# A recommendation tower on one core: first and last tile in another order, and some gathered rows fetched by SyncE

## The chip, the cores and the metric

One NeuronCore of a Trainium2 chip. The engines meant below are PE (TensorE), DVE (VectorE), ACT (ScalarE), POOL (GpSimd) and SP (SyncE). The metric is the device time of one execution in microseconds; the median of three runs before is 549.97 us (549.01 to 550.38).

## The reference

A batch of 2048 samples has 27 feature ids each. Each id picks a row of 128 floats from its feature's table (1000 to 125000 rows). Per sample, all pairs of the 27 rows give 351 inner products. The 27 x 128 embedding values, the 351 products and 16 dense values are multiplied by `W_top1` (3823 x 512), with bias and relu, then by `W_top2` (512 x 256), with bias and relu, then by `W_top3` (256 x 1):

```python
e = jnp.stack([tbl_f[ids[:, f]] for f in range(27)], axis=1)       # 2048 x 27 x 128
interactions = jnp.einsum('bfd,bgd->bfg', e, e)                    # upper triangle: 351
h = concat([e.reshape(B, -1), interactions[triu], dense_ctx], 1)   # 2048 x 3823
y = relu(relu(h @ W_top1 + b_top1) @ W_top2 + b_top2) @ W_top3
```

## The kernel before

The batch is cut into 16 tiles of 128 samples. Of the 27 features 26 are gathered (`GATHERED`): POOL issues one indirect DMA per feature and tile (line 291), which reads 128 ids from `ids_sb` and fetches 128 rows of 512 bytes into `rows[:, f, :]`, one buffer per feature. One feature (`PICKED`) has its whole table in SBUF; its rows come from a product of one-hot matrices `hot` (built by DVE, line 407) with the table, for two tiles at a time (`pick_rows`).

The 26 features are handled in seven chunks (`SIZES`, 4, 4, 4, 4, 4, 3, 3). For each chunk PE waits for its gathers and transposes the rows into one of two PSUM banks `trans` (line 546); ACT rounds them to the high half `emb_hi` (line 332), DVE subtracts that to get the low half `emb_lo` (line 445) and copies the transposed rows to `embT` (line 436). PE then multiplies each feature three times (high by high weight, high by low weight, low by high weight: lines 550, 551, 554) into the accumulator `acc` of the tile. POOL may gather a chunk for the next tile as soon as PE has transposed the same chunk of this one (semaphore `transposed`).

When all of `embT` of a tile is there, PE computes the pair products per sample into `gram` in four bursts (`BURSTS`, line 617), DVE brings them into rows (`products_by_sample`, line 455) and into `extra` (`extras`), PE transposes `extra` (line 633) and multiplies it (`multiply_extras`), which ends the tile's first layer. ACT applies relu (line 346), PE transposes the hidden values (line 655), ACT and DVE split them into halves (lines 352 and 480), PE multiplies the second layer into `misc` (`second_layer`), and DVE adds the bias, applies relu and reduces with `w3` (`last_layers`, lines 490 and 492). These late stages of a tile run between the chunks of the following tile.

The order on each engine is written out by hand: `step(tile, prev, n)` of each engine, run for n = 0 to 16, with `prev` the tile before. The last call, with no tile, is the tail. In tile 0 the weights arrive in 16 pairs of blocks (SP, `load_weights`) and are split into halves by ACT and DVE (`split_weights`); the PSUM banks `misc`, `acc[1]` and `gram` hold high halves meanwhile, and DVE then clears `gram` (line 528) before PE writes products into it. SP's queue holds all plain loads, seven loads of pick ids that each wait for DVE, and the store of the result.

Of the kernel before, what the change touches and what calls it, by code (L numbers as in the profile page):

```python
# [13 lines left out]
P = 128  # L14
# [13 lines left out]
SIZES = [4, 4, 4, 4, 4, 3, 3]  # L28
# [24 lines left out]
BURSTS = 4  # L53
# [43 lines left out]
def weights_after(q):  # L97

    return range(2 * q + 2, min(2 * q + 4, W_PAIRS))


def hots_in(tile, q):

    if tile.t == 0:
        return {3: [(0, 0)], 4: [(0, 1)], 5: [(0, 2), (0, 3)]}.get(q, [])
    return [(tile.pair + 1, q - 1)] if tile.parity == 1 and 1 <= q <= HOTS and tile.t + 1 < TILES else []
# [7 lines left out]
def build(nc, ids, pick_ids, dense, tables, picked_tables, weights, b2, w3, out):  # L114
    with ExitStack() as ctx:
# [39 lines left out]
        pick_ids_sb = [sb(f"pick_ids_sb{k}", [P, PAIR], I32) for k in range(len(PICKED))]  # L155
# [22 lines left out]

        w_loaded = [sem(f"w_loaded{j}") for j in range(W_PAIRS)]
        small_loaded = sem("small_loaded")  # L180
        first_ids_loaded = sem("first_ids_loaded")
        ids_loaded = sem("ids_loaded")
        pick_ids_loaded = [sem(f"pick_ids_loaded{k}") for k in range(len(PICKED))]
# [16 lines left out]
        gram_cleared = sem("gram_cleared")  # L200
# [3 lines left out]
        rows_free = sem("rows_free")  # L204
# [23 lines left out]
        def _(sp):  # L228
            def load_pick_ids(pair, k):
                if pair >= 1:  # L230

                    sp.wait_ge(hot_ready, ((pair - 1) * HOTS + (k + 1) * TABLE_HOTS) * HOT_BLOCKS)
                sp.dma_start(pick_ids_sb[k][:, :], pick_ids[pair, k].partition_broadcast(P)
                             ).then_inc(pick_ids_loaded[k], 16)
# [8 lines left out]
            def load_table(k):  # L243
                load_pick_ids(0, k)
# [23 lines left out]
        def _(pool):  # L268
# [8 lines left out]
            def step(tile, prev, n):  # L277
# [6 lines left out]
                for q, features in enumerate(CHUNKS):  # L284
# [3 lines left out]

                    pool.sem_inc(rows_free, 1)
                    for f in features:  # L290
# [9 lines left out]
        def _(act):  # L300
            def split_weights(j):
                act.wait_ge(w_loaded[j], 16)
                if j >= 2:

                    act.wait_ge(w_lo_ready, 2 * j - 2)
                for k, bank in enumerate(high[j % 2]):
                    nc.scalar.copy(bank.bitcast(F32R), w_raw[:, 2 * j + k, :]).then_inc(w_high_ready, 1)
# [6 lines left out]
            def pick_halves_hi(pair):  # L314
                act.wait_ge(hot_used, (pair + 1) * HOTS)
# [38 lines left out]
            def step(tile, prev, n):  # L354
# [5 lines left out]
                for q in range(NQ):  # L360
# [15 lines left out]
        def _(dve):  # L376
# [5 lines left out]
            def split_weights(j):  # L382
                dve.wait_ge(w_hi_ready, j + 1)
                for k, bank in enumerate(high[j % 2]):
                    dve.wait_ge(w_high_ready, 2 * j + k + 1)
                    nc.vector.tensor_tensor(w_lo[:, 2 * j + k, :], w_raw[:, 2 * j + k, :], bank,
# [7 lines left out]
            def make_hot(pair, g):  # L394
# [5 lines left out]
                if part == 0:  # L400
                    dve.wait_ge(pick_ids_loaded[k], 16 * (pair + 1))
# [3 lines left out]
                for b in range(HOT_BLOCKS):  # L405
                    row = part * HOT_BLOCKS + b
                    nc.vector.tensor_scalar(hot[g % 2][:, b, :], pick_ids_sb[k][:, :], row_number[:, row:row + 1],  # L407
# [7 lines left out]
            def pick_raw(tile):  # L415
                if tile.parity == 1:
# [66 lines left out]
            def last_layers(prev, n):  # L483
# [6 lines left out]
                nc.vector.tensor_tensor(h2[:, :], misc[:, :H2], b2_sb[:, :], ALU.add).then_inc(h2_ready, 1)  # L490
# [5 lines left out]
            def step(tile, prev, n):  # L496

                before = {2: extras_lo, 4: h1_lo, 6: last_layers}
# [3 lines left out]
                for q in range(NQ):  # L502
                    if prev is not None and q in before:
                        before[q](prev, n)
                    if tile is not None:
                        if q == NQ - 1:
                            embedding_raw(tile, q, n)
                        embedding_lo(tile, q)
                    if prev is not None and q == 0:
                        products_by_sample(prev, n)  # L510
                        extras(prev, n)
                    if tile is not None:
                        if q < NQ - 1:
                            embedding_raw(tile, q, n)
                        if picks_taken_after(tile, q):
                            pick_halves_lo(tile.pair)
                            pick_raw(tile)
                        if tile.parity == 1 and q == 0:
                            pick_raw(tile)
                    if n == 0:  # L520
# [4 lines left out]
                        if q == NQ - 1:  # L525

                            dve.wait_ge(w_lo_ready, W_BLOCKS)
# [223 lines left out]
```

## Time and profile before

| what | value |
| --- | --- |
| median of three runs | 549.97 us (549.01 to 550.38) |
| the profiled execution | 548.5 us |
| its span, first to last instruction | 546.6 us |
| PE busy | 503.9 us (92%) |
| POOL busy | 395.0 us (72%) |
| DVE busy | 247.8 us (45%) |
| ACT busy | 121.4 us (22%) |
| mean granted TensorE clock | 0.991 |

Busy times come from one profiled execution. A matmul's recorded time overlaps that of the next one, as matmuls are pipelined. A busy share is a mean over the whole span; the rows in order of time, further down, show the start, one steady tile and the tail apart. "x416" is a count of instructions, and the bracket at the end of a row is the idle time of that engine just before, with what ended it.

### The profile page before, as it was taken

The page shows a single profiled execution, that of the slowest core. Times are in us where ns is not written, and L with a number is a line of the kernel's source. Part 1 is how long each engine was busy: PE and PEld are TensorE (multiplying, and loading weights), DVE is VectorE, ACT ScalarE, POOL GpSimd, SP SyncE. Part 2 cuts the span into 40 slices and gives each one's busy share as a digit, 9 for nine tenths or more (in the row PEclk, how much of TensorE's full clock was granted, in tenths as well). Part 3 has the DMA queues.
Part 4 walks back from the last instruction along what each step waited for, and adds up shares of the span by engine and source line. Part 5 has one row for each costly group of instructions (what it writes and reads, how often), then busy time and mean ns, then how long its engine had stood idle before and what let it go on. Part 6 is the DMA issues. An engine that isn't in the chain of part 4 may idle for free.

```text
span 546.6 us, 14497 instructions
## 1 busy us (share of the span) xinstructions
PE 503.9 (92%) x6384; PEld 406.1 (74%) x6384; DVE 247.8 (45%) x492; ACT 121.4 (22%) x218; POOL 395.0 (72%) x423
## 2 busy tenths in 40 slices
PE   0683999999999999999999999999999999999886
PEld 0463787878878787787878788787878778777774
DVE  2686442626453452635344263545425264433433
ACT  4894111202111120211112120211112021111201
POOL 6777777777777777777777777777777777777720
PEclk9997999999999999999999999999999999999999
DMA  7784222221222222222222222222222112222200
GB/s 270 257 249 135 55 62 57 54 54 52 61 57 53 55 54 64 55 54 55 61 55 54 55 54 64 55 53 56 61 56 55 53 53 54 55 54 55 54 25 2
DMA packets 17838, 38.78 MB, mean 71 GB/s; under 512 B 7409, under 2 KB 8945, under 8 KB 17777
## 3 DMA queue, kind: packets, MB, share of 16 engines
q0 software_dynamic: 13312, 27.29, 19.1%
q1 hardware_dynamic: 4464, 10.58, 6.0%
q8 instruction: 50, 0.82, 0.6%
q14 instruction: 12, 0.09, 0.1%
HBM read 37.83 MB, written 0.01 MB: 69 GB/s over the span
## 4 chain that ended last, share of the span: by engine, by line
PE 58%; POOL 23%; issue 9%; ACT 4%; DVE 3%; DMA 2%; POOLq 0%; ACTq 0%; DVEq 0%
POOL rows L291 23%; PE acc L550 15%; PE acc L554 13%; PE acc L551 13%; PE gram L617 5%; PE trans L546 5%; DMA rows<-table,ids_sb 2%; DVE emb_lo L445 1%; PE misc L550 1%; PE misc L554 1%; PE misc L551 1%; ACT emb_hi L332 1%; ACT w_hi L308 1%; PE picks L569 1%; PE misc L655 1%
## 5 line engine op out<-in xcount | busy, mean ns | idle before, releaser
L291 POOL DMA_INDIRECT rows<-table,ids_sb x416 | 394.2, 948 | 128.3 <-issue 124.0
L550 PE MATMUL acc<-w_hi,emb_hi 128*128 128x512 f32 x416 | 175.5, 422 | 2.5 <-DVE emb_lo L445 2.2
L554 PE MATMUL acc<-w_hi,emb_lo 128*128 128x512 f32 x416 | 165.4, 398 | 0.0
L551 PE MATMUL acc<-w_lo,emb_hi 128*128 128x512 f32 x416 | 165.0, 397 | 0.0
L445 DVE TENSOR_TENSOR emb_lo<-trans,emb_hi 128x512 fp32r<-128x512 f32 (+1 forms) x112 | 72.8, 650 | 197.3 <-ACT emb_hi L332 190.8
L332 ACT CAST emb_hi<-trans 128x512 fp32r<-128x512 f32 (+1 forms) x112 | 62.2, 556 | 250.9 <-PE trans L546 166.9
L550 PEld LDWEIGHTS acc<-w_hi,emb_hi 128*128 128x128 f32 x416 | 79.1, 190 | 20.2 <-issue 4.8
L554 PEld LDWEIGHTS acc<-w_hi,emb_lo 128*128 128x128 f32 x416 | 78.7, 189 | 19.4
L551 PEld LDWEIGHTS acc<-w_lo,emb_hi 128*128 128x128 f32 x416 | 79.0, 190 | 14.1
L546 PE MATMUL trans<-ident,rows 128*128 128x128 f32 x416 | 67.1, 281 | 22.1 <-DMA rows<-table,ids_sb 21.9
L436 DVE COPY embT<-trans 128x512 f32<-128x512 f32 (+1 forms) x112 | 72.1, 644 | 0.0
L546 PEld LDWEIGHTS trans<-ident,rows 128*128 128x128 f32 x416 | 47.6, 142 | 30.4 <-DMA rows<-table,ids_sb 14.8
L617 PEld LDWEIGHTS gram<-embT 128*27 128x27 f32 x4096 | 44.2, 105 | 31.9 <-issue 27.8
L617 PE MATMUL gram<-embT 128*27 128x27 f32 x4096 | 53.7, 193 | 9.7 <-DVE gram L528 7.0
L455 DVE STREAM_TRANSPOSE prod<-gram 128x864 f32<-128x864 f32 x16 | 30.9, 1934 | 4.1 <-PE gram L617 4.0
L490 DVE TENSOR_TENSOR h<-misc,b_sb 128x256 f32<-128x256 f32 x16 | 6.8, 424 | 45.7 <-PE misc L554 45.7
L346 ACT ACTIVATE prod<-acc 128x512 f32<-128x512 f32 x16 | 9.6, 597 | 71.8 <-PE acc L554 71.8
L480 DVE TENSOR_TENSOR second_lo<-misc,second_hi 128x512 fp32r<-128x512 f32 x16 | 11.1, 691 | 31.8 <-ACT second_hi L352 31.8
L407 DVE TENSOR_SCALAR hot<-pick_ids_sb,row_number 128x256 fp32r<-128x256 int32 x64 | 19.7, 351 | 0.0
L550 PE MATMUL acc<-w_hi,second_hi 128*128 128x512 f32 x48 | 19.2, 399 | 0.6 <-ACT second_hi L339 0.6
L569 PE MATMUL picks<-hot,table_hi 128*128 128x256 f32 x64 | 16.7, 283 | 3.1 <-DVE hot L407 3.1
L551 PE MATMUL acc<-w_lo,second_hi 128*128 128x512 f32 x48 | 19.1, 397 | 0.0
(54 smaller groups left out, 337.9 us busy)
## 6 DMA issues: line engine op xcount, KB each, us to landing
w_raw<-weights SPq DMA_DIRECT2D x16, 512.0 KB, 4.8
rows<-table,ids_sb POOLq DMA_INDIRECT x416, 2.5
pick_ids_sb<-pick_ids SPq DMA_DIRECT2D x8, 128.0 KB, 3.2
table_raw<-table SPq DMA_DIRECT2D x1, 512.0 KB, 6.9
ids_sb<-ids SPq DMA_DIRECT2D x1, 195.0 KB, 2.5
b_sb<-b SPq DMA_DIRECT2D x1, 128.0 KB, 5.1
w_sb<-w SPq DMA_DIRECT2D x1, 128.0 KB, 5.7
dense_sb<-dense SPq DMA_DIRECT2D x1, 128.0 KB, 5.8
```

The lines of the kernel that those rows point to most:

```text
L291: nc.gpsimd.indirect_dma_start(rows[:, f, :], None, tables[f], bass.IndirectOffsetOnAxis(ap=ids_sb[:, tile.t * GATHERS + f:tile.t * GATHER ...
L332: nc.scalar.copy(emb_hi[b][:, :width], trans[b][:, :width]).then_inc(hi_ready, 1)
L407: nc.vector.tensor_scalar(hot[g % 2][:, b, :], pick_ids_sb[k][:, :], row_number[:, row:row + 1], None, ALU.is_equal).then_inc(hot_ready, 1)
L436: nc.vector.tensor_copy(embT[:, :, f0:f0 + count], trans[b][:, :count * P].rearrange("d (f s) -> d s f", f=count)).then_inc(raw_ready, 1)
L445: nc.vector.tensor_tensor(emb_lo[b][:, :width], trans[b][:, :width], emb_hi[b][:, :width].bitcast(F32), ALU.subtract).then_inc(lo_ready, 1)
L455: nc.vector.transpose(prod[:, :].rearrange("p (f g) -> p g f", g=FEATURES), gram[:, :, 0:FEATURES].rearrange("p s g -> p g s")).then_inc(p ...
L546: last = nc.tensor.transpose(trans[tile.bank(q)][:, a * P:(a + 1) * P], rows[:, f, :], ident[:, :])
L550: nc.tensor.matmul(into, hi, weight_hi, start=first, stop=False)
L551: nc.tensor.matmul(into, hi, weight_lo, start=False, stop=False)
L554: return nc.tensor.matmul(into, lo, weight_hi, start=False, stop=final)
L569: nc.tensor.matmul(into, table_hi[k][:, row, :], hot[g % 2][:, b, :], start=row == 0, stop=False)
L617: last = nc.tensor.matmul(gram[BLOCK32 * c:BLOCK32 * c + FEATURES, s, 0:FEATURES], e, e, start=True, stop=True)
```

## The change

The chunks become 4, 4, 4, 4, 4, 4, 2 features. Two of the sixteen weight pairs (`LATE` = 14 on) are split during tile 1 instead of tile 0, without the detour over PSUM. `gram` is no longer cleared. The products come in two bursts. Between two tiles PE now runs burst 0, the last chunk's matmuls, the next tile's first transposes, the pick matmuls, burst 1, the second transposes. In the last tile the pick matmuls run ahead of the last transposes, half of chunk 5 is multiplied ahead of the products and half behind them, and the second layer, written to the idle bank `trans[0]`, begins when the high halves are there. The second layer of all other tiles runs after chunk 3 rather than chunk 4, and DVE's `last_layers` behind the last chunk's `embedding_lo`. The pick ids of all later pairs come as one load.

Beside this, POOL leaves out the last gathered feature (`SIDE`) in tiles 5, 9 and 13. SP fetches its rows instead: it reads sixteen ids at once from SBUF into registers and issues one DMA of one row for each, 128 per tile, into `side_rows`. From the second of these tiles on it waits until PE has transposed the previous contents. PE transposes `side_rows` in place of `rows[:, SIDE, :]` in those tiles.

```diff
-SIZES = [4, 4, 4, 4, 4, 3, 3]
+SIZES = [4, 4, 4, 4, 4, 4, 2]
-BURSTS = 4
+LATE = W_PAIRS - 2
+BURSTS = 2
+SIDE_TILES = [5, 9, 13]
+SIDE = GATHERS - 1
+SIDE_IDS_AT_ONCE = 16
 def weights_after(q):
-    return range(2 * q + 2, min(2 * q + 4, W_PAIRS))
+    return {NQ - 2: [LATE - 2], NQ - 1: [LATE - 1]}.get(q, range(2 * q + 2, 2 * q + 4))
+def late_weights_after(n, q):
+    return {(1, 1): [LATE], (1, 2): [LATE + 1]}.get((n, q), [])
...
+def gathers_of(t, q):
+    return [f for f in CHUNKS[q] if not (f == SIDE and t in SIDE_TILES)]
...
         (SP)
-            for pair in range(1, TILES // 2):
-                for k in range(len(PICKED)):
-                    load_pick_ids(pair, k)
+            def fetch_side_rows(i):
+                if i >= 1:
+                    sp.wait_ge(transposed, tile_of(SIDE_TILES[i - 1]).chunks(NQ - 1))
+                for at in range(0, P, SIDE_IDS_AT_ONCE):
+                    numbers = side_ids_sb[0:1, i * P + at:i * P + at + SIDE_IDS_AT_ONCE]
+                    loads, found = nc.values_load_multi_w_load_instructions(
+                        numbers, engines=[mybir.EngineType.SP], min_val=0, max_val=tables[SIDE].shape[0] - 1)
+                    for p, row in enumerate(found):
+                        sp.dma_start(side_rows[at + p:at + p + 1, :], tables[SIDE][bass.ds(row, 1), :]
+                                     ).then_inc(side_loaded[i], 16)
+            for k in range(len(PICKED)):
+                load_pick_ids(1, TILES // 2, k)
+            sp.dma_start(side_ids_sb[:, :], side_ids[:, :]).then_inc(side_ids_loaded, 16)
+            sp.wait_ge(side_ids_loaded, 16)
+            for i in range(len(SIDE_TILES)):
+                fetch_side_rows(i)
         (POOL)
-                    pool.sem_inc(rows_free, 1)
-                    for f in features:
+                    for f in gathers_of(tile.t, q):
         (DVE)
-                            dve.wait_ge(w_lo_ready, W_BLOCKS)
-                            nc.vector.memset(gram[:, :, :], 0.0).then_inc(gram_cleared, 1)
+                    for j in late_weights_after(n, q):
+                        split_weights(j)
         (PE)
+                fetched = q == NQ - 1 and tile.t in SIDE_TILES
+                if fetched:
+                    pe.wait_ge(side_loaded[SIDE_TILES.index(tile.t)], 16 * P)
...
+                    of = side_rows[:, :] if fetched and f == SIDE else rows[:, f, :]
...
+            def between_tiles(tile, prev, n):
+                products(prev, n, 0)
+                multiply_rows(prev, NQ - 1, n - 1)
+                transpose_rows(tile, 0, n)
+                multiply_picks(prev, n)
+                products(prev, n, 1)
+                transpose_rows(tile, 1, n)
+            def after_the_last(prev, n):
+                products(prev, n, 0)
+                products(prev, n, 1)
+                multiply_rows(prev, NQ - 2, n - 1, first=2)
+                multiply_rows(prev, NQ - 1, n - 1)
+                transpose_extras(prev, n)
+                multiply_extras(prev, n)
+                transpose_h1(prev, n)
+                second_layer(prev, n)
...
-                after = {0: transpose_extras, 1: multiply_extras, 2: transpose_h1, 4: second_layer}
+                after = {0: transpose_extras, 1: multiply_extras, 2: transpose_h1, 3: second_layer}
                 for q in range(NQ - 1):
+                    if n == TILES - 1 and q == NQ - 2:
+                        multiply_rows(tile, q, n, end=2)
+                    else:
                         multiply_rows(tile, q, n)
...
+                    if n == TILES - 1 and q + 2 == NQ - 1:
+                        multiply_picks(tile, TILES)
+                    if q + 2 < NQ:
                         transpose_rows(tile, q + 2, n)
```

## Rows read from the trace of the kernel before

**Rows 1.** The page's part 1: busy time, share of the span, instructions.

```profile
PE 503.9 (92%) x6384; PEld 406.1 (74%) x6384; DVE 247.8 (45%) x492; ACT 121.4 (22%) x218; POOL 395.0 (72%) x423
```

**Rows 2.** The page's part 5: busy, mean ns of one, idle before and its releaser.

```profile
L291 POOL DMA_INDIRECT rows<-table,ids_sb x416 | 394.2, 948 | 128.3 <-issue 124.0
```

**Rows 3.** POOL in order of time: start us, us; the first gather and number 414.

```profile
3.41 1.10 POOL L291 DMA_INDIRECT rows<-table,ids_sb  x1 [1.85 <-DMA ids_sb<-ids]
...
520.67 0.94 POOL L291 DMA_INDIRECT rows<-table,ids_sb  x1 [0.30 <-issue]
```

**Rows 4.** The chain that ended last: start, us; one gather, issue to landing.

```profile
519.42 2.47 DMA rows<-table,ids_sb
```

**Rows 5.** PE in order of time: first transposes of tile 1 and of tile 9.

```profile
60.23 0.66 PE L546 MATMUL trans<-ident,rows 128*128 128x128 f32 x4
...
311.26 0.63 PE L546 MATMUL trans<-ident,rows 128*128 128x128 f32 x4
```

**Rows 6.** Waits of PE from 46 us on: us in total, times, longest.

```profile
PE trans L546 <- DMA rows<-table,ids_sb: 3.4, 7, 0.9
```

**Rows 7.** Busy by stretch (x instructions): PE, PEld, DVE, ACT, POOL; PEclk, DMA share, GB/s.

```profile
46.00:57.00 11.00, 3.96 (x74) 3.16 (x73) 4.68 (x8) 4.69 (x8) 8.43 (x9) 0.53 0.26 68
...
62.40:95.00 32.60, 32.25 (x410) 26.29 (x408) 15.33 (x33) 5.56 (x11) 24.67 (x27) 1.00 0.22 58
```

**Rows 8.** All engines in order of time: the end of tile 0.

```profile
47.28 0.40 DVE L419 COPY embT<-picks 128x128 f32<-128x128 f32 x1
...
52.29 0.91 DVE L528 MEMSET gram<- 128x1024 f32 x1 [0.29 <-DVE w_lo L386]
...
53.35 0.97 PE L617 MATMUL gram<-embT 128*27 128x27 f32 x64 [7.04 <-DVE gram L528]
```

**Rows 9.** PE in order of time: the tail.

```profile
526.54 0.49 PE L546 MATMUL trans<-ident,rows 128*128 128x128 f32 x3
528.16 1.27 PE L617 MATMUL gram<-embT 128*27 128x27 f32 x128 [1.13 <-DVE embT L436]
529.36 0.50 PE L550 MATMUL acc<-w_hi,emb_hi 128*128 128x512 f32 x1
...
531.65 1.53 PE L617 MATMUL gram<-embT 128*27 128x27 f32 x128
533.11 0.50 PE L550 MATMUL acc<-w_hi,emb_hi 128*128 128x512 f32 x1
...
536.02 0.49 PE L633 MATMUL misc<-ident,extra 128*128 128x128 f32 x3
...
542.18 0.39 PE L550 MATMUL misc<-w_hi,second_hi 128*128 128x256 f32 x1 [1.40 <-DVE second_lo L480]
```

**Rows 10.** DVE in order of time: the tail.

```profile
527.55 0.55 DVE L436 COPY embT<-trans 128x384 f32<-128x384 f32 x1
...
533.23 1.93 DVE L455 STREAM_TRANSPOSE prod<-gram 128x864 f32<-128x864 f32 x1 [4.03 <-PE gram L617]
...
535.45 0.17 DVE L469 COPY extra<-prod 128x13 f32<-128x13 f32 x1
```

**Rows 11.** ACT in order of time: the high half of the last hidden values.

```profile
540.81 0.58 ACT L352 CAST second_hi<-misc 128x512 fp32r<-128x512 f32 x1 [0.75 <-PE misc L655]
```

**Rows 12.** DMA issues up to 44 us: count, KB each, median us to landing.

```profile
DMA packets 4061, 11.41 MB, mean 259 GB/s; under 512 B 934, under 2 KB 1418, under 8 KB 4060
...
w_raw<-weights SPq DMA_DIRECT2D x16, 512.0 KB, 4.8
rows<-table,ids_sb POOLq DMA_INDIRECT x33, 3.9
...
pick_ids_sb<-pick_ids SPq DMA_DIRECT2D x1, 128.0 KB, 5.7
...
ids_sb<-ids SPq DMA_DIRECT2D x1, 13.0 KB, 1.7
```

**Rows 13.** SP's queue in order of time: start us, us; three plain loads.

```profile
39.07 0.43 SPq L254 DMA_DIRECT2D b_sb<-b  x1
39.55 0.50 SPq L255 DMA_DIRECT2D w_sb<-w  x1
40.10 0.43 SPq L257 DMA_DIRECT2D dense_sb<-dense  x1
```

More of the change, by code:

```diff
@@ L111, in picks_taken_after, with gathers_until, build @@
     return tile.parity == 0 and q == (NQ - 1 if tile.t == 0 else 1)
-def build(nc, ids, pick_ids, dense, tables, picked_tables, weights, b2, w3, out):
+def gathers_of(t, q):
+    return [f for f in CHUNKS[q] if not (f == SIDE and t in SIDE_TILES)]
+def gathers_until(t, q):
+    return sum(len(gathers_of(u, q)) for u in range(t + 1))
+def build(nc, ids, pick_ids, side_ids, dense, tables, picked_tables, weights, b2, w3, out):
     with ExitStack() as ctx:
@@ L228, in _, with load_pick_ids @@
         def _(sp):
[L229 to L233, printed above, removed]
+            def load_pick_ids(first, end, k):
+                sp.dma_start(pick_ids_sb[k][:, first:end, :], pick_ids[k, first:end].partition_broadcast(P)
                              ).then_inc(pick_ids_loaded[k], 16)
@@ L302, in split_weights @@
                 act.wait_ge(w_loaded[j], 16)
[L303 to L307, printed above, removed]
+                if j < LATE:
+                    if j >= 2:
+                        act.wait_ge(w_lo_ready, 2 * (j - 1 if j == LATE - 1 else j - 2) + 2)
+                    for k, bank in enumerate(high_of(j)):
+                        nc.scalar.copy(bank.bitcast(F32R), w_raw[:, 2 * j + k, :]).then_inc(w_high_ready, 1)
                 nc.scalar.copy(w_hi[:, 2 * j:2 * j + 2, :], w_raw[:, 2 * j:2 * j + 2, :]).then_inc(w_hi_ready, 1)
@@ L496, in step @@
             def step(tile, prev, n):
-                before = {2: extras_lo, 4: h1_lo, 6: last_layers}
+                before = {2: extras_lo, 4: h1_lo}
                 if n == 0:
@@ L507, in step @@
                             embedding_raw(tile, q, n)
+                            if picks_taken_after(tile, q):
+                                pick_raw(tile)
                         embedding_lo(tile, q)
+                    if prev is not None and q == NQ - 1:
+                        last_layers(prev, n)
                     if prev is not None and q == 0:
@@ L545, in transpose_rows @@
                 for a, f in enumerate(CHUNKS[q]):
-                    last = nc.tensor.transpose(trans[tile.bank(q)][:, a * P:(a + 1) * P], rows[:, f, :], ident[:, :])
+                    of = side_rows[:, :] if fetched and f == SIDE else rows[:, f, :]
+                    last = nc.tensor.transpose(trans[tile.bank(q)][:, a * P:(a + 1) * P], of, ident[:, :])
                 last.then_inc(transposed, 1)
@@ L583, in multiply_picks, with multiply_rows @@
                 last.then_inc(pick_multiplied, 1)
-            def multiply_rows(tile, q, n):
+            def multiply_rows(tile, q, n, first=0, end=CHUNK):
                 if n == 0:
@@ L596, in multiply_rows @@
                 pe.wait_ge(lo_ready, tile.chunks(q))
-                for a, f in enumerate(CHUNKS[q]):
+                for a, f in list(enumerate(CHUNKS[q]))[first:end]:
                     part = slice(a * P, (a + 1) * P)
@@ L601, in multiply_rows @@
                     last = lo_pass(acc[tile.parity][:, :], emb_lo[tile.bank(q)][:, part], w_hi[:, f, :], False)
-                last.then_inc(multiplied, 1)
+                if end >= len(CHUNKS[q]):
+                    last.then_inc(multiplied, 1)
             def products(prev, n, burst):
@@ L686, in step @@
-                if tile is not None:
+                    after_the_last(prev, n)
+                    return
+                if prev is None:
                     transpose_rows(tile, 0, n)
-                if tile is not None and prev is not None:
-                    products(prev, n, 3)
-                if tile is not None:
                     transpose_rows(tile, 1, n)
-                after = {0: transpose_extras, 1: multiply_extras, 2: transpose_h1, 4: second_layer}
+                else:
+                    between_tiles(tile, prev, n)
@@ L700, in step @@
                     if prev is not None and q in after:
                         after[q](prev, n)
-                    if tile is not None and q + 2 < NQ:
+                    if n == TILES - 1 and q + 2 == NQ - 1:
+                        multiply_picks(tile, TILES)
+                    if q + 2 < NQ:
                         transpose_rows(tile, q + 2, n)
@@ L745 @@
     out = nc.dram_tensor("out", (P, TILES), F32, kind="ExternalOutput").ap()
-    build(nc, ap["ids"], ap["pick_ids"], ap["dense"], [ap[f"table{f}"] for f in GATHERED],
+    build(nc, ap["ids"], ap["pick_ids"], ap["side_ids"], ap["dense"], [ap[f"table{f}"] for f in GATHERED],
           [ap[f"table{f}"] for f in PICKED], ap["weights"],
```

83 lines of the change are left out of this document (43 added, 40 removed).

## The prediction

> **What bounds the kernel now.** I read the shares of the engines first, then POOL's own times, PE's waits, and the two ends of the span in order of time. PE is busy 92% of the span [rows 1], which looks like the bound, but a matmul's modelled end overlaps the next one's start, so that share does not decide. POOL's row does: 416 gathers of 0.948 us with 128.3 us of idle in front of them, 124.0 of it plain issue [rows 2], so POOL waits for almost nothing and simply issues. From the first gather at 3.41 to number 414 at 520.67 there are 413 steps [rows 3], 517.26/413 = 1.2524 us per gather and 26 x 1.2524 = 32.56 per tile. A late gather lands 2.47 us after its start [rows 4].
>
> PE walks nearly as slowly. Its first transposes of tile 1 and of tile 9 start at 60.23 and 311.26 [rows 5], 251.03/8 = 31.38 us per tile without waiting. After 46 us it waits for gathered rows 7 times, 3.4 us in all [rows 6]. So two chains run side by side: POOL's and, 3.4 us shorter, PE's. At the start PE lost its place: it stands 7.04 us in front of the first products, for DVE's clear of `gram`, and in 46 to 57 us the granted clock is 0.53 of full, against 1.00 later [rows 7, 8]. After the last transposes at 526.54 there are 20 us of tail, in which POOL has nothing to do [rows 9].
>
> **The three gathers.** POOL issues 413 instead of 416: 3 x 1.2524 = 3.76 us. The last chunk is now 2 features and the one before it 4, so the last gather of chunk 5 stays tile 15's 24th; it starts at 520.67 - 3.76 = 516.91 and lands at 519.4. The removed `sem_inc` per chunk I cost at nothing: it stands inside the same 1.25.
>
> **The first tile.** Gone are the clear, and two of sixteen weight pairs move into tile 1. The products then wait for chunk 6 in `embT` and the pick copy, which in the old order ended at 47.28 + 0.40 = 47.7 [rows 8]; so PE starts them 5.6 us earlier or more, and without 7 us of idle the stretch at 0.53 should go too (of 11 us at half speed PE was busy in 3.96 [rows 7], so about 2 us). PE's chain would reach the last transposes at 526.54 - 3.4 - 7.6 = 515.5. That lead is not time saved: POOL decides. It is cover. The two late pairs cost ACT one pass each and DVE two subtractions each in tile 1; PE's lead and 1.2 us per tile (32.56 - 31.38) hide them. With the cover gone PE's chain is at 523.1, still no later than what POOL allows below.
>
> **The end.** At 519.4 PE transposes chunk 5 (four transposes are at most 0.66 [rows 5]; they overlap what follows, I take 0.4). Then chunk 4 and the picks, 15 matmuls; 12 take 533.11 to 536.02 = 2.91 [rows 9], so 3.6: chunk 6 is transposed at 523.4 (its rows landed at 521.9). Half of chunk 5, 6 matmuls, 1.45: 524.85; under it DVE copies chunk 6 to `embT` (three features were 0.55 [rows 10]; `last_layers`, which stood ahead, now comes behind). The products go as two bursts without matmuls between: the old pairs took 528.16 to 529.36 and 531.65 to DVE's start at 533.23, 1.2 + 1.5 = 2.7 [rows 9, 10]: 527.55. Twelve matmuls are left, to 530.45; meanwhile DVE needs 533.23 to 535.62, 2.4 us, for the extras [rows 10]: 529.95, just hidden. So the extras are transposed at 530.45 instead of 536.02, 5.57 earlier. The last layer starts on the high halves, ready at 540.81 + 0.58 = 541.39, rather than at 542.18 [rows 9, 11]: 0.73 after a semaphore's step. Sum: 5.57 + 0.73 = 6.3 us.
>
> **SyncE's rows.** This is the part that no row of before shows. SP now issues 128 DMAs of one row for each of tiles 5, 9 and 13, each with registers read from SBUF and a computed address. PE's transposes of chunk 6 wait for all 128; behind them on PE stand the rest of the tile and everything after, and ACT and DVE wait for PE. POOL does not: it has the next tile's chunks 0 to 5, 24 gathers, to go on with. SP itself waits until the tile before has left `side_rows`; behind that stand only the later rows and the store of `out`.
>
> The time allowed: from tile 5's chunk 6 to tile 9's POOL issues 4 x 26 - 1 = 103 gathers, 129.0 us; less 0.3 for the transposes and 1.7 for the last row's landing (the small ids load [rows 12]) leaves 127, or 0.99 us per row. The price per row: a plain DMA of SP is 39.07 to 40.10 for two steps, 0.515 [rows 13]; that is the low end. The high end is POOL's 1.25, the one row where the issuing engine works out addresses. Between them I add up: 0.515; a read of sixteen ids, taken as one round trip like the 1.7 us load, 0.11 per id; register and bounds instructions, between 0 and the 0.30 that POOL spends between two gathers [rows 2], say 0.2. That is 0.83 us, nearer to SP's own row, since DMA and engine are the same. A fetch takes 128 x 0.83 = 106 us of 127, and 0.93 with all of the 0.30. The first fetch has more room: from about 47 us (SP's last plain load is at 40.10, then the ids) to tile 5's chunk 6, whose 24th gather starts at 3.41 + 153 x 1.2524 = 195.0, lands 2.47 later and has 3.7 us of PE's work behind it, so about 201.
>
> No row here shows a register load. The Trainium skill, in "Runtime: NRT & Kernel Launch", section "Instruction fetch mechanics", puts one at about 200 ns per register even in bulk; by that (an estimate) sixteen cost 3.2 us, 0.2 per id, the row 0.92 and the slack of a fetch 9 us instead of 21. The Trainium skill, in "DMA: Bandwidth & Descriptors", section "Latency and other measured facts", gives a floor of about 600 ns that unrolling spreads out; by that it is 0.04 and the row 0.76. Both leave the forecast as it is; the first makes the rival below likelier.
>
> The pick ids now come as one load for seven pairs, seven times the 128 KB; 512 KB of weights took 4.8 us [rows 12], so below 10 us from about 41, and the first use is in tile 1, after 60 in the old order. `second_layer` one chunk earlier and ACT's wait for the pick copy (0.40 us on DVE) lie under matmuls.
>
> So the profiled execution goes from 548.5 (span 546.6 and 1.9 around it) to 542.2. The median shown is 549.97, 1.5 above; taken from it: 543.7.
>
> **Rivals.**
> A. SP is too slow. Over 0.99 us a row PE stands at tile 9 for s = 128r - 127, and the third fetch, begun s late, makes it 2s at tile 13; in the last two tiles PE wins back 2 x 1.18 = 2.3. At r = 1.10, midway between my sum with its upper terms and POOL's 1.25, s = 13.8 and the loss 25.3: 569. At 1.05: 556. At 1.026 it eats the whole gain. At 1.25 the first fetch is late as well and the time about 615. For it: no row shows what a read, a bounds check and an address take on SP, and the room is only 0.16 us per row (0.99 - 0.83); against it: with every upper term of my sum the row is still 0.93. Chance 0.31.
> B. The tail gives nothing: the DVE chain from gram to the extras is not covered (0.5 us of slack), or PE reaches tile 15 late. Then 3.76 us remain: 546.2. Against it: each cover is a row of the same length as now. Chance 0.05.
> C. SP's DMAs slow POOL's gathers. It would take 0.015 us per gather, 1.2%, to lose it all: 550. Against it: in the first 44 us, with SP's loads at 259 GB/s, gathers land after 3.9 instead of 2.5 us [rows 12], but 33 of them still issue on the same 1.25 grid. Chance 0.04.
>
> **Numbers.** My forecast has 0.60: 543.7, by itself 541.5 to 546. In A, r from 0.99 to 1.02 is still a gain (0.03), to 1.03 no change (0.02), above it slower (0.26); B is faster; C no change 0.03, slower 0.01. A difference under 0.3% (1.6 us) can't be told from none here. Faster 0.60 + 0.03 + 0.05 = 0.68, same 0.05, slower 0.27. The low end is the forecast's own; the high end goes to r = 1.07 (s = 10, 2s - 2.3 = 17.7: 561.4, rounded up to 562) and leaves out some 0.18 above it.
>
> **What would show it.** SP's DMAs for one fetch within 127 us, about 0.83 apart; no wait of PE for SP's queue at tiles 5, 9, 13. POOL's last gather near 519.4 + 0.95. PE's wait for `gram` gone and the clock at 1.00 after 20 us; PE then waiting about 1 us per tile for gathers. The extras' transposes about 7 us after chunk 6's, against 9.5 now. I am wrong if a fetch takes over 127 us, if gathers step by more than 1.26, or if PE's last transposes come later than 524.

## The result, and the profile after

The changed kernel takes **545.8 us** (median, 545.31 to 547.10) against 549.97: a ratio of 0.9939, with a 95% interval of 0.9924 to 0.9953. The forecast was 543.7. It is a gain, 4.2 us where 6.3 were worked out. The profiled execution takes 545.62 (span 543.8) where the working gave 542.2 (span 540.3), so the trace has 3.5 us to account for. The medians hide part of that: before's profile lay 1.5 us below its median, after's only 0.2, and from trace to trace the gain is 2.9 us.

The engines' shares and POOL's row of the page after, with the new DMAs of SyncE (busy us, share, count; then busy and mean ns, idle before and what ended most of it):

```profile
PE 501.3 (92%) x6384; PEld 407.5 (75%) x6384; DVE 252.3 (46%) x491; ACT 120.0 (22%) x214; POOL 394.1 (72%) x420
L332 POOL DMA_INDIRECT rows<-table,ids_sb x413 | 393.3, 952 | 126.9 <-issue 122.8
side_rows<-table SPq DMA_DIRECT2D x384, 0.5 KB
```

PE's share is the 92% of before [rows 1] and says as little as it did. POOL's row answers [rows 2]: three gathers fewer, but the mean went from 948 to 952 ns. 384 one-row DMAs are SP's.

What ended PE's waits from 46 us on (us in all, times, longest):

```profile
PE trans L602 <- DMA rows<-table,ids_sb: 10.8, 16, 1.2
PE gram L676 <- issue: 2.8, 6, 1.9
```

Against [rows 6] the wait for gathered rows rose from 3.4 us in 7 to 10.8 in 16: PE has its lead and spends it waiting for POOL. No line names `side_rows`. The 7.0 us for DVE's clear are gone, and a new line has come, a wait of the products for nothing that the profile shows, 1.9 us at its longest.

The first tile after (one group from the timeline: start, duration; then the window 46 to 57 us, in the columns of [rows 7]):

```profile
45.67 1.84 PE L676 MATMUL gram<-embT 128*27 128x27 f32 x128 [0.55 <-issue]
46.00:57.00 11.00, 10.61 (x276) 8.46 (x262) 6.97 (x13) 5.29 (x9) 8.26 (x10) 1.00 0.26 76
```

The products begin at 45.67 instead of 53.35 [rows 8], and the stretch that ran at 0.53 of full clock [rows 7] is at 1.00, PE busy 10.61 of 11 us where it had been 3.96. One fall of the clock is new: 0.51 from 28.4 to 31.9 us, where the kernel before has 1.00.

**SyncE's price.** The instructions of the two lines of the fetch (count: min/median/max ns, first and last start in us), and the first fetch in SP's timeline:

```profile
L293 SPq FUSED_REGOPS  x384: 147/147/178, 48.5 to 422.0; - x192
L293 SPq SEQ_ASSERT  x384: 18/18/28, 48.7 to 422.2; - x192
L293 SPq TENSOR_LOAD <-side_ids_sb x24: 1133/1223/1264, 47.3 to 416.9; - x24
```
```profile
L296 SPq FUSED_REGOPS  x384: 37/37/42, 52.6 to 428.4; - x192
L296 SPq MOVE side_rows<-table x384: 29/29/29, 52.7 to 428.5; - x192
L296 SPq DMA_DIRECT2D side_rows<-table x384: 224/225/306, 52.7 to 428.5; - x192
```
```profile
52.74 91.38 SPq L296 DMA_DIRECT2D side_rows<-table  x128
```

One read of sixteen ids is 1.22 us, 0.076 each; bounds run from 48.5 to 52.6, 0.256 per id; sixteen DMAs then take 6.85 us, 0.43 each, the two register instructions in front of each (0.037 and 0.029) included. Together 0.76 per row against the 0.83 forecast. The fetch runs from 47.3 to the last of 91.38 us of DMAs at 144.1, some 97 us of the 127 allowed (106 forecast), and SP waits for PE before the next one:

```profile
SPq L293 <- PE trans L602: 91.6, 2, 59.1
```

The read lies far below the 200 ns per register that the Trainium skill gives in "Runtime: NRT & Kernel Launch", section "Instruction fetch mechanics"; it lies nearer to the floor of about 600 ns spread over a batch that it has in "DMA: Bandwidth & Descriptors", section "Latency and other measured facts". A run below adds a second size.

**The tail**, PE's timeline (start, duration, count, idle before), to be held against [rows 9]:

```profile
524.87 0.38 PE L602 MATMUL trans<-ident,rows 128*128 128x128 f32 x2
...
526.58 1.77 PE L676 MATMUL gram<-embT 128*27 128x27 f32 x189
530.27 0.76 PE L676 MATMUL gram<-embT 128*27 128x27 f32 x67 [1.92 <-issue]
530.96 0.50 PE L606 MATMUL acc<-w_hi,emb_hi 128*128 128x512 f32 x1
...
533.87 0.49 PE L692 MATMUL misc<-ident,extra 128*128 128x128 f32 x3
...
539.32 0.38 PE L606 MATMUL trans<-w_hi,second_hi 128*128 128x256 f32 x1 [0.68 <-ACT second_hi L395]
```

256 products should have taken 2.7 us. After 189 of them PE stands 1.92 us with nothing that this view names as awaited, and the whole takes 4.38. That pause is called the hole below.

**POOL's lost time.** DVE and POOL in the timeline of after, at both of its long gathers and at the end:

```profile
27.92 1.22 DVE L438 TENSOR_TENSOR table_lo<-table_raw,table_hi 128x1024 fp32r<-128x1024 f32 x1
28.03 1.92 POOL L332 DMA_INDIRECT rows<-table,ids_sb  x1 [0.30 <-issue]
...
60.18 1.28 DVE L433 TENSOR_TENSOR w_lo<-w_raw,w_hi 128x512 fp32r<-128x512 f32 x2
60.44 1.84 POOL L332 DMA_INDIRECT rows<-table,ids_sb  x1 [0.30 <-issue]
...
518.36 0.94 POOL L332 DMA_INDIRECT rows<-table,ids_sb  x1 [0.30 <-issue]
...
520.86 0.94 POOL L332 DMA_INDIRECT rows<-table,ids_sb  x1 [0.30 <-issue]
```

The last gather of chunk 5 starts at 518.36 (the line two gathers ahead of the last one, 520.86) instead of 516.91: 1.45 late. The two long gathers exceed 0.95 by 0.97 and 0.89. Each began while DVE subtracted with both inputs in SBUF, and ended 0.81 us (27.92 + 1.22 to 29.95) and 0.82 us (61.46 to 62.28) after that subtraction (at 60.18 two stand in a row; the end is that of the second). Together the two are 1.86 us; POOL's first gather started 0.49 earlier than before's (2.92 for 3.41 [rows 3]).

### The profile page after: what moved, and what is told of

Its sections match the earlier page's. It is cut to its first block, busy times and chain, and to the rows that moved or that the text cites. A ratio compares the mean times of both kernels' runs of the same rounds, so it can differ in the third digit from the quotient of the medians.

```text
span 543.8 us, 16318 instructions
## 1 busy us (share of the span) xinstructions
PE 501.3 (92%) x6384; PEld 407.5 (75%) x6384; DVE 252.3 (46%) x491; ACT 120.0 (22%) x214; POOL 394.1 (72%) x420
## 4 chain that ended last, share of the span: by engine, by line
POOL 53%; PE 24%; issue 18%; DMA 3%; DVE 1%; ACT 0%; POOLq 0%; DVEq 0%
POOL rows L332 53%; PE acc L606 6%; PE acc L610 5%; PE acc L607 5%; DMA rows<-table,ids_sb 3%; PE gram L676 2%; PE trans L602 2%; PE picks L626 1%; PE picks L625 1%; PE misc L714 0%; DVE prod L504 0%; PE misc L607 0%; PE misc L606 0%; PE misc L610 0%; DMA ids_sb<-ids 0%
## 5 line engine op out<-in xcount | busy, mean ns | idle before, releaser
L485 DVE COPY embT<-trans 128x512 f32<-128x512 f32 (+1 forms) x112 | 73.3, 654 | 20.9 <-PE trans L602 19.8
L454 DVE TENSOR_SCALAR hot<-pick_ids_sb,row_number 128x256 fp32r<-128x256 int32 x64 | 21.2, 374 | 0.0
L395 ACT CAST second_hi<-misc 128x512 fp32r<-128x512 f32 x16 | 9.4, 587 | 43.0 <-PE misc L714 43.0
L350 ACT CAST w_hi<-w_raw 128x1024 fp32r<-128x1024 f32 x16 | 16.7, 1047 | 0.0
```

The source lines that it names most:

```text
L350: nc.scalar.copy(w_hi[:, 2 * j:2 * j + 2, :], w_raw[:, 2 * j:2 * j + 2, :]).then_inc(w_hi_ready, 1)
L485: nc.vector.tensor_copy(embT[:, :, f0:f0 + count], trans[b][:, :count * P].rearrange("d (f s) -> d s f", f=count)).then_inc(raw_ready, 1)
```

## The experiments

The theory to begin with: SP's rows are hidden, and the missing time is the hole in the products plus POOL's long gathers. Its rivals: SP's DMAs slow POOL, or the new order itself costs what it gives.

**The order alone.** The changed kernel without any fetch by SP; POOL gathers all 416 features.

```diff
-SIDE_TILES = [5, 9, 13]
+SIDE_TILES = []
```

> The new order of first and last tile alone; POOL gathers all 416 features, SP fetches no rows. Theory (the three gathers are worth three of POOL's 1.25 us steps, and SP's row fetches cost POOL nothing; the two long gathers of the changed kernel, 1.92 us at 28 and 1.84 at 60, come from DVE's subtractions with both inputs in SBUF, which this kernel keeps): 545.8 + 3.8 = 549.6, the two long gathers still there. Rival (SP's register reads and row DMAs hold up POOL): the long gathers are gone, and only 1.9 us comes back, 547.7.

Measured: 548.89 us, a ratio of 0.9987 (0.9976 to 0.9997), 0.7 us under before on the same chip (549.62). The hole, and POOL's longest gather with the two subtractions it stands beside:

```profile
61.06 1.28 DVE L427 TENSOR_TENSOR w_lo<-w_raw,w_hi 128x512 fp32r<-128x512 f32 x2
61.90 1.25 POOL L326 DMA_INDIRECT rows<-table,ids_sb  x1 [0.30 <-issue]
...
532.05 0.74 PE L670 MATMUL gram<-embT 128*27 128x27 f32 x66 [1.95 <-issue]
```

The hole is there without SP's fetch (the products begin at 528.32), so the order makes it. POOL's mean step is 1.2524, as before. One sign of the theory did not come: the two long gathers are not there, as the rival had said, and the time lies between both forecasts. But the rival's reason falls: with no fetch by SP a gather is still lengthened, to 1.25 us, and it ends 0.81 us after the subtraction (62.34 to 63.15), as the long ones do. How long it gets goes by when it starts, and that differs from trace to trace.

**The fetch alone.** Before, with SP's rows, the fewer gathers and the pick ids in one load; first and last tile in the old order.

```diff
+SIDE_TILES = [5, 9, 13]
...
-            for pair in range(1, TILES // 2):
-                for k in range(len(PICKED)):
-                    load_pick_ids(pair, k)
...
+            for i in range(len(SIDE_TILES)):
+                fetch_side_rows(i)
```

> SP's row fetches alone, in the old order of tiles, chunks and bursts (with the pick ids in one load). Theory: POOL ends 3.76 us earlier but PE, which stood only 3.4 us behind it and still waits 7 us for the clear of gram, becomes the later chain: gain 3.4, 546.5; no gather over 1.5 us after tile 0. Rival (SP holds up POOL): long gathers appear here too, gain 1.9, 548.0.

Measured: 545.21, 0.9924 (0.9907 to 0.9941). The gain is 4.4 us where the theory had 3.4, and the fetch alone can't be told from the whole change (0.9939). PE's waits from 46 us on and its last transposes:

```profile
PE gram L651 <- DVE gram L558: 7.0, 1, 7.0
```
```profile
523.77 0.49 PE L580 MATMUL trans<-ident,rows 128*128 128x128 f32 x3
```

No line for gathered rows is left among PE's waits: PE, not POOL, is now the later chain. Its first tile still costs the 7.0 us. POOL's mean step is 1.2546, with one long gather of 1.75 us under the table's subtraction.

**One feature of chunk 5 between the two bursts of products.**

```diff
             products(prev, n, 0)
+            multiply_rows(prev, NQ - 2, n - 1, first=2, end=3)
             products(prev, n, 1)
-            multiply_rows(prev, NQ - 2, n - 1, first=2)
+            multiply_rows(prev, NQ - 2, n - 1, first=3)
```

> The changed kernel, but in the tail one feature's three matmuls stand between the two bursts of products. Theory (256 products in a row outrun the supply of PE's instructions, which is the hole of 1.92 us at 528.3): the hole shrinks below 0.4 us, extras are transposed about 7.5 us after chunk 6 instead of 9.0, time 545.8 - 1.5 = 544.3. Rival (the hole belongs to a place in the program and comes whatever stands around it): the hole stays, time 545.8 or a little more.

Measured: 544.26, 0.9905 (0.9887 to 0.9924). The products in PE's timeline:

```profile
524.83 1.27 PE L676 MATMUL gram<-embT 128*27 128x27 f32 x128
...
526.93 0.69 PE L676 MATMUL gram<-embT 128*27 128x27 f32 x58
528.74 0.79 PE L676 MATMUL gram<-embT 128*27 128x27 f32 x70 [1.12 <-issue]
...
532.03 0.55 PE L692 MATMUL misc<-ident,extra 128*128 128x128 f32 x3 [0.21 <-DVE extra L518]
```

Three matmuls went in, 0.8 us of work; the hole shrank by 0.8, from 1.92 to 1.12 (the theory had less than 0.4), and still ended 3.91 us after the first product (3.69 in after), after 186 of them. So the resumption has its time from the start of the burst, and work put ahead of it is nearly free there. But it is then missing as cover behind the products: the extras wait for DVE and come 8.91 us behind chunk 6 (523.12), where after has 9.00 and the theory 7.5. That the time is the theory's 544.3 is therefore luck: in this trace no gather is over 1.26 us, and POOL's last one starts at 519.08, 1.78 earlier than in after's.

**The late weights' high half in PSUM**, so that their subtractions in tile 1 read one input from there.

```diff
-            return high[0 if j == LATE - 1 else j % 2]
+            return high[0 if j == LATE - 1 else 1 if j >= LATE else j % 2]
...
-                    high_half = high_of(j)[k] if j < LATE else w_hi[:, 2 * j + k, :].bitcast(F32)
+                    high_half = high_of(j)[k]
```

> The changed kernel, but the two late weight pairs are subtracted from a high half in PSUM (the gram banks), as the other fourteen are, instead of from the one in SBUF. Theory (a DVE subtraction with both inputs in SBUF holds up POOL's gather): the gather at 60 us takes 0.94 instead of 1.84, the one at 28 us (beside the table's subtraction, unchanged) stays long, time 544.9. Rival (the long gather has nothing to do with it): it stays, 545.8.

Measured: 544.65, 0.9917 (0.9899 to 0.9935). The two subtractions and the gather, DVE and POOL:

```profile
27.66 1.22 DVE L438 TENSOR_TENSOR table_lo<-table_raw,table_hi 128x1024 fp32r<-128x1024 f32 x1
27.95 1.74 POOL L332 DMA_INDIRECT rows<-table,ids_sb  x1 [0.30 <-issue]
...
60.73 1.28 DVE L433 TENSOR_TENSOR w_lo<-w_raw,gram 128x512 fp32r<-128x512 f32 x2
61.41 0.95 POOL L332 DMA_INDIRECT rows<-table,ids_sb  x1 [0.30 <-issue]
```

The two subtractions from 60.73 on are as long as after's, but the gathers from 60.16 to 63.90 take 0.94 to 0.95, also the one at 61.41 that starts under them; the table's, still all in SBUF, lengthens its gather to 1.74. The last gather starts at 519.52 instead of 520.86, 1.34 earlier, of which 0.89 is the gather at 60 us. That is the gather's lengthening shown by taking its cause away. Against the changed kernel the medians differ by 1.2 us, and the intervals overlap.

**The changed kernel once more**, nothing edited.

> The changed kernel once more, beside the next three. 545.8, from 544.5 to 547 by the phase between POOL's gathers and DVE's two-input subtractions: any gather over 1.2 us ends 0.81 us after such a subtraction ends.

Measured: 545.89 (544.51 to 546.91), 0.9937 (0.9919 to 0.9955). In this trace POOL's longest gather is one of 1.25 us (it ends 0.82 us after a subtraction), and POOL steps by 1.2524; its last one starts at 518.88, 1.98 us earlier than in the first trace, and chunk 6 is transposed at 522.95. Yet the span is 543.5, for another reason:

```profile
524.66 1.77 PE L676 MATMUL gram<-embT 128*27 128x27 f32 x189
528.42 0.76 PE L676 MATMUL gram<-embT 128*27 128x27 f32 x67 [1.98 <-issue]
...
530.30 0.63 PE L607 MATMUL acc<-w_lo,emb_hi 128*128 128x512 f32 x1
530.73 0.63 PE L610 MATMUL acc<-w_hi,emb_lo 128*128 128x512 f32 x1
...
533.56 0.49 PE L692 MATMUL misc<-ident,extra 128*128 128x128 f32 x3
```
```profile
528.00:532.00 4.00, 3.58 (x75) 2.94 (x76) 2.32 (x4) 0.00 (x0) 0.00 (x0) 0.74 0.02 4
```

After the hole of 1.98 us the matmuls step by 0.43 us, from 0.234 ahead of it: the granted clock fell to its lower level (1.2 GHz; 0.74 on the mean of 528 to 532) from 529.9 to 533.3. The extras are 10.61 us behind chunk 6 instead of 9.00; some 1.5 of it is the clock. The order alone shows the same at the same place (10.57). So the traces of one kernel differ in two ways that cancel here: whether gathers meet subtractions, and whether the clock falls in the tail.

**Two ids read at once instead of sixteen.**

```diff
-SIDE_IDS_AT_ONCE = 16
+SIDE_IDS_AT_ONCE = 2
```

> The changed kernel, but two ids per register read instead of sixteen. Theory (a read takes 1.2 us whatever it holds): 0.61 instead of 0.08 us per id, a row 1.25 us instead of 0.71, a fetch 160 us; the first is 8 us late at tile 5, the others 33 us each, and the time follows the prediction's rule 2s - 2.3 on top: about 618. Rival (200 ns per register): a read of two takes 0.4, a row 0.84, a fetch 108 us, in time everywhere: 545.8.

Measured: 568.68 in one execution. The read, and PE's transposes of tiles 9 and 13:

```profile
L293 SPq TENSOR_LOAD <-side_ids_sb x192: 636/722/902, 46.8 to 482.4; - x192
```
```profile
343.51 0.45 PE L602 MATMUL trans<-ident,rows 128*128 128x128 f32 x1 [12.28 <-issue]
...
485.72 0.45 PE L602 MATMUL trans<-ident,rows 128*128 128x128 f32 x1 [15.27 <-issue]
```

Two ids cost 0.72 us and sixteen 1.22: neither the same for any number nor a price per register, but about 0.65 and 0.036 per id. The second fetch's 128 DMAs spread over 138.32 us, 1.09 a row. By rival A's own formula s = 128 x 1.09 - 127 = 12.5 and the loss 2s - 2.3 = 22.7, hence 545.8 + 22.7 = 568.5; measured 568.68. That it fits to 0.2 us is in part luck: PE stands 12.28 us at tile 9 and another 15.27 at tile 13, 27.6 instead of 2s = 25.0, and wins back 4.7 instead of 2.3 (its waits for gathers fall from 10.8 us to 5.3). Both forecasts of this run missed. So A's mechanism is real: the changed kernel stayed clear of it by its price, at 0.76 a row against 0.99.

**Four tiles instead of three**, only three tiles apart.

```diff
-SIDE_TILES = [5, 9, 13]
+SIDE_TILES = [4, 7, 10, 13]
```

> The changed kernel with SP's rows in tiles 4, 7, 10 and 13 instead of 5, 9 and 13. Theory (POOL's steps set the end; PE waits for gathers 10.8 us after 46 us and can follow): one step less, 1.25 us, 544.5. Rival (a fetch of 91.4 us does not fit three tiles less one gather, 96 us, with its landing): PE waits for the rows from tile 7 on, 545.8 or more.

Measured: 546.1, 0.9949 (0.9931 to 0.9967). Three tiles are 3 x 26 - 1 = 77 gathers, 96.4 us, and a fetch takes 97 and its landing. PE's waits from 46 us on:

```profile
PE trans L602 <- issue: 5.4, 3, 3.0
PE trans L602 <- DMA rows<-table,ids_sb: 2.1, 5, 0.6
```

The three later fetches come late by up to 3.0 us each, 5.4 in all, and eat what one gather fewer gives; chunk 6 is transposed 5.57 us behind POOL's last gather start (524.51 and 518.94), where after has 4.01, so PE is the later chain.

**More work between the bursts**: both left features of chunk 5 between them, and the picks behind chunk 6.

```diff
             products(prev, n, 0)
-            products(prev, n, 1)
             multiply_rows(prev, NQ - 2, n - 1, first=2)
+            products(prev, n, 1)
             multiply_rows(prev, NQ - 1, n - 1)
+            multiply_picks(prev, n)
```

> The changed kernel, but in the tail six matmuls stand between the two bursts, and the pick matmuls go behind chunk 6 instead of ahead of its transposes. Theory (PE's products can't end before about 3.8 + 0.7 us after they begin, as the next instructions come only then; what stands between them is free): chunk 6 transposed 0.7 earlier, the hole at most 0.5, extras 8.6 us behind chunk 6: 1.1 us less, 544.7. Rival (the hole of 1.1 to 1.9 comes on top of what stands between): extras 9.7 or more behind chunk 6, 545.8 or more.

Measured: 544.02, 0.9899 (0.9881 to 0.9916).

```profile
523.90 0.38 PE L602 MATMUL trans<-ident,rows 128*128 128x128 f32 x2
...
529.72 0.79 PE L676 MATMUL gram<-embT 128*27 128x27 f32 x70 [0.63 <-issue]
533.02 0.55 PE L692 MATMUL misc<-ident,extra 128*128 128x128 f32 x3 [0.22 <-DVE extra L518]
```

POOL's last gather is at 520.61, a quarter of a microsecond from after's, and the extras are transposed 0.85 earlier, though the hole is now 0.63. What gains is chunk 6, which comes 3.29 us behind the last gather start, where it was 4.01. Behind it nothing is gained: the products end 6.54 us after chunk 6's transposes (6.09 in after), the extras wait for DVE's chain, which no longer has matmuls enough above it, and come 9.12 us behind chunk 6, against 9.00 in after, 8.6 in the theory and 9.7 or more in the rival.

**Six tiles in the new order**, with two cures (the table's and the late weights' high halves in PSUM, and the tail of the run above) and room for SP (two `side_rows` buffers, and no bounds instructions on SP).

```diff
-SIDE_TILES = [5, 9, 13]
+SIDE_TILES = [3, 5, 8, 10, 12, 14]
...
-        side_rows = sb("side_rows", [P, DIM])
+        side_rows = [sb(f"side_rows{b}", [P, DIM]) for b in range(2)]
...
-                if i >= 1:
+                if i >= 2:
```

> The changed kernel with: SP's rows in tiles 3, 5, 8, 10, 12 and 14, into two buffers in turn and without the bounds checks (0.26 us per id); weights and table subtracted from a high half in PSUM everywhere; the tail of e8_tail_fill. Theory: three more steps of POOL gone, 3.75; no long gather, 0.9 to 1.8; tail 0.6; no half clock in the tail, 0.7 on average: from 545.9 to about 539.6, PE still waiting for gathers here and there. Rival (PE becomes the later chain once POOL is six steps shorter, or SP's rows come late): 541.5 or more, no wait of PE for gathers after 100 us, or waits for the rows of SP.

Measured: **539.56** (539.45 to 540.03), 0.9817 (0.9803 to 0.983), 10.2 us under before (549.77), faster than both kernels and steady.

```profile
PE trans L615 <- DMA rows<-table,ids_sb: 4.0, 6, 0.9
```
```profile
517.92 0.38 PE L615 MATMUL trans<-ident,rows 128*128 128x128 f32 x2
...
526.99 0.55 PE L705 MATMUL misc<-ident,extra 128*128 128x128 f32 x3 [0.20 <-DVE extra L531]
```

No gather is over 1.2 us, POOL steps by 1.2509 and its last gather is at 514.45; PE still has lead to spend, 4.0 us of waits.

**The same six tiles in the old order** (the fetch alone with six tiles, two buffers and no bounds instructions).

> The kernel before with the same six tiles fetched by SP (two buffers, no bounds checks), and nothing of the new order. Theory (with three tiles PE already is the later chain in the old order, with no wait for a gather after 46 us): three steps less of POOL are worth nothing, 545.2 as with three tiles. Rival (POOL still sets the end): 541.5.

Measured: 544.83, 0.9896 (0.9877 to 0.9914), 0.4 us under the fetch alone with three. PE's waits and last transposes:

```profile
PE gram L652 <- DVE gram L559: 7.0, 1, 7.0
```
```profile
523.14 0.49 PE L581 MATMUL trans<-ident,rows 128*128 128x128 f32 x3
```

POOL's last gather is at 516.21, 4.1 us earlier than in the fetch alone, and PE's last transposes only 0.6. PE, delayed by the 7.0 us of its first tile, is the bound.

## Why the prediction was right, and where its sum missed

The kernel became faster, and SP's queue, the largest risk, held its room; but two terms of the sum were mis-sized, and the span was forecast 3.5 us too short. That the median still lies in the forecast's own 541.5 to 546, by 0.2 us, is in part luck: of its gain of 4.2 the traces show 2.9, and the rest is how far each profile lay from its median.

**The three gathers.** Three of them are gone, but the last gather of chunk 5 started at 518.36 instead of 516.91. This term missed by 1.45 us: the working took 1.2524 for each step and put the price of DVE's subtractions on POOL at nothing, and the change gives four of them, those of the late weights, a second input in SBUF. The kernel before has the table's subtraction too, but in its trace the gather beside it took only 1.04. In after's trace two gathers were held long. In the second trace of the same kernel hardly any was, and chunk 5's last gather came at 516.38.

**The first tile.** Held: the wait for the clear is gone, the window's clock is at 1.00, and PE's waits for gathers show the lead as cover and not as time. "The clock at 1.00 after 20 us" did not hold from 28.4 to 31.9 us. "PE's chain is at 523.1 without the cover" held: six tiles in the old order have it at 523.14, three at 523.77, so the tenth is luck.

**The end, up to chunk 6.** From the last gather of chunk 5 to the transposes of chunk 6 it was to be 6.5 us and was 6.51 (518.36 to 524.87). The latter lies past 524, which the prediction named as a sign of being wrong: it is the 1.45 us of POOL, since the second trace has 522.95.

**The products.** This is the largest miss: 4.38 us instead of 2.7, +1.68. The two bursts were priced from two that stood nine matmuls apart [rows 9]. That they would run on without a pause when put together was assumed; no row of before had 256 in a row. A hint stood in rows 9: of the two halves the second takes 1.53 us for the same 128 products, the first 1.27. From the transposes to the products it was 1.71 instead of 1.45, so the extras come 9.00 us behind chunk 6, where the prediction named about 7 as its sign.

**The rest of the tail.** Twelve matmuls 2.91, as said. The extras hide DVE's chain with 0.4 us to spare (533.45 to 533.87; 0.5 forecast). From the extras to the last layer 5.45 us instead of 6.16 [rows 9]: 0.71 gained for 0.73. So 1.45 + 0.02 + 0.26 + 1.68 + 0.01 = 3.42 is how late the extras are (533.87 for 530.45), and the last 0.08 comes behind them.

**SyncE's rows.** 0.76 us for 0.83, 97 us for 106, no wait at tiles 5, 9, 13. Inside the sum the parts moved: the read was 0.076 for 0.11, bounds and registers 0.256 + 0.066 = 0.32 for 0.2 (above the 0.30 taken as their high end), and what is left of the DMA's 0.43, 0.36, for 0.515, below the plain one that stood as its low end. The parts offset each other.

**The rivals.** A did not come, with 0.23 us a row to spare; at two ids a read it came, at the time its formula gives, though by two parts that offset each other. B's first mechanism (DVE's chain uncovered) shows only in the runs that put matmuls between the bursts; B's figure, 546.2, lies 0.4 from the measurement, by the hole and not by B's reason. C falls: with SP fetching, POOL's mean step is 1.2524 in the second trace of the changed kernel, as without. Longer means go with long gathers, and all over 1.2 us start under a subtraction with both inputs in SBUF.

**What the parts are worth.** The order alone gains 0.7 us, the fetch alone 4.4, both 4.2 (3.4 when measured again). The working put 2.5 us of the 6.3 on the end of the new order (6.3 - 3.76). The products take 1.68 of these and the stretch ahead of them 0.26, and some 0.6 is left, which fits the 0.7 of the order alone. Chunk 6 comes 4.01 us behind POOL's last gather start, in the old order 3.37 (526.54 against 523.17), but that was in the forecast (523.4 against 519.4). What the order does give is PE's lead, and that pays only once POOL is shorter still: with six tiles it separates 539.56 from 544.83, 5.3 us. In this comparison only the new-order kernel has the two cures. Three steps of POOL are 3.76 of the 6.3 us between the changed kernel (545.89) and its six tiles, and if the other 2.6 are the cures', 2.7 of the 5.3 are the order's; this is an estimate, as no run has six tiles in the new order without the cures.

**What the hole waits for.** No experiment isolated it, but its place after 184 to 190 products, each some 9 ns, speaks for a supply of instructions that the products outrun, and the DMA records of the traces bear that out. Queue q8 moves instructions in 50 transfers of 16 KB each, 0.82 MB in all; for PE's 12768 matmuls and weight loads that is one per 255 instructions, or about 128 products with their loads. In after's tail just one of them stands between 514.6 and 531.4 us, from 527.93 to 528.89 (queue, kind, transfers, MB, share of 16 engines in the window 527.92 to 528.9):

```profile
q8 instruction: 1, 0.02, 6.1%
```

The products go on at 530.27, 1.38 us after its end. In all nine traces with a hole in the tail this transfer starts 1.35 to 1.56 us after the first product, and the products go on 1.22 to 1.39 us after it ends. The longest hole (2.20, four tiles) has the longest transfer of the six with all products in one piece (1.33 us). Pauses elsewhere fit: wherever in these traces one product starts over 0.4 us after the last of the same burst (twelve times in first and middle tiles, in the old order too), it starts 1.26 to 1.52 us after the end of such a transfer. So 128 products last 1.2 us, and the transfer for the next ones and what follows it 2.3 or more. This is shown by times alone; no run changed the supply. The Trainium skill, in "Runtime: NRT & Kernel Launch", section "Instruction fetch mechanics", has an engine's next block fetched while it executes the current one, mostly hidden; by these times the hole is a case where 1.9 us were not.

**Open.** What makes the clock fall stays open: of six traces with a hole of 1.92 to 2.20 us two have the fall (holes of 1.95 and 1.98), four not, among them those of 1.97 and 2.20; of the three with a hole of 1.12 or less none has it. Filling the hole gained nothing behind chunk 6, as above; whether it keeps the clock up three traces can't show.

## What to carry to other kernels

When two chains run nearly level, a gain on one is worth only what the other allows: measure each part of a change alone and both together, since here 0.7 and 4.4 made 4.2, and the cover that looked idle paid (some 2.7 us by the estimate above) as soon as the other chain was cut further. Price a burst of short instructions from a burst of the same length, not from two halves of it with other work between, and look at when its instructions arrive. An idle engine's queue can take over row fetches one by one, if the room per row is known; here 0.76 us a row on SP bought 1.25 us per 128 rows on POOL.

## What the runs showed of the hardware

A gather that starts while DVE runs a subtraction with both inputs in SBUF does not end until 0.80 to 0.83 us after the subtraction's end, so 0.95 us becomes up to 1.97 (six tiles in the old order); with one input in PSUM the same subtraction leaves it alone, and so does one with both in SBUF that begins after the gather (after: 56.58, 0.94 us, with the subtraction from 56.79). Where a second subtraction follows at once, the end that counted was the first's in five cases and the second's in two. The Trainium skill, in "SBUF — State Buffer", section "Who interferes with whom", has a DVE instruction with two SBUF inputs contend with a GpSimd instruction that reads SBUF, and one with at most one SBUF input, outside the 2-port modes, not; the traces agree, with these numbers. The same section tells of a probe in which `tensor_tensor` did not stall a DMA; here, where POOL's gather reads its ids from SBUF, it does, by up to 1.0 us.

On SP a read of ids from SBUF costs about 0.65 us and 0.036 per id (a straight line through 0.72 for two and 1.22 for sixteen), the bounds instructions 0.256 per id, and a one-row DMA with a computed address 0.43 with its register instructions, less than the plain loads of the first 41 us (0.515, [rows 13]).

256 products of 128x27 in one run stop after some 189 of them for 1.92 to 2.20 us, in each of six traces of the new order; with nine matmuls between the halves, in the old order, the second half takes 1.20 to 1.50 us, the first 1.20. The stop ends 1.2 to 1.4 us after a 16 KB transfer of instructions has ended, in nine of nine traces. And the granted clock can fall to 1.2 GHz for 3.4 us, from 1.5 us after that stop on, in two of the six; it costs about 1.5 us.
